# A four-layer network on one core: an int8-rounded layer's tiles written in line, layer 3's keys made once, and three attention loops in another order

### What is the reference?

```python
def activation_quant(x):                       # per token
    s = 127 / clip(max(abs(x), axis=-1), 1e-5)
    return clip(round(x * s), -128, 127) / s
h = silu(bit_linear(x, w_gate)) * bit_linear(x, w_up)      # 256 -> 1024
h = ln_weight * h * rsqrt(mean(h * h) + 1e-6)
return bit_linear(h, w_down)                               # 1024 -> 256; bit_linear rounds its input
```

### What was edited?

1. **Bit layer.** The hardware loop goes; the 8 tiles stand in line. TensorE makes the gate and up product two tiles ahead, and transposes a tile's result back one tile later. VectorE's queue for tile t is: norm weight and largest of t, `to_stream` of t-2, three small factors, `middle` of t+1, second rounding of t. The first rounding becomes a ScalarE operation, in place (`round_up`); two of the five small operations, the variance and `DQ2`, go to GpSimd, which now does three per tile. `lora_pe` moves from between the last tile's products to before the last but one down product.
2. **Layer 3.** The query heads are taken in another order, such that both groups of queries use the same group of keys. So keys are made once: three calls of `heads_pe`, `heads_act` and `rope_dve` per batch in place of four, and the reordering is done while the weights are loaded, by 29 DMAs in place of 2, all of which TensorE awaits. Some steps of the three engines change places.
3. **Layers 0 and 1.** Steps change places in the queues of TensorE, ScalarE and VectorE; no work is added or taken out.

```diff
 # layer 0's attention, TensorE, ScalarE, VectorE (per batch b)
+                    self.turn_pe(pe, b, 2)
                     self.mix_pe(pe, b, 0)
-                    self.turn_pe(pe, b, 2)
...
                     self.scores_t_pe(pe, b, 2)
+                    if b:
+                        self.out_pe(pe, b - 1)
                     self.mix_pe(pe, b, 1)
-                    if b:
-                        self.out_pe(pe, b - 1)
...
+                    self.units_exp_act(act, b, 0)
                     if b:
                         self.exp_act(act, b - 1, 3)
...
+                    if b:
+                        self.norm_dve(dve, b - 1, 0)
                     self.made_dve(dve, b, 0)
-                    if b:
-                        self.norm_dve(dve, b - 1, 0)
 # layer 1's attention, VectorE (per batch b)
+                    self.add_dve(dve, b, 0)
+                    self.max_dve(dve, b, 3)
+                    self.scan_dve(dve, b, 0, True, 1)
                     if b == 0:
                         self.gate_dve(dve, 2)
                         self.gate_dve(dve, 3)
-                    self.add_dve(dve, b, 0)
-                    self.max_dve(dve, b, 3)
-                    self.scan_dve(dve, b, 0, True, 1)
                     self.values_dve(dve, b)
+                    self.add_dve(dve, b, 1)
                     self.max_dve(dve, b, 4)
-                    self.add_dve(dve, b, 1)
...
 # layer 3's attention
+            def at(self, n):
+                return slice(4, 6) if n == 0 else slice(2 * n - 2, 2 * n)
...
-                        mm = pe.matmul(bank[j][:, at:at + T - q0], m[rows, GROUPS + g, k * P:k * P + P], m[rows, g, q0:T],
+                        mm = pe.matmul(bank[j][:, at:at + T - q0], m[rows, GROUPS + g // 2, k * P:k * P + P], m[rows, g, q0:T],
...
-                pe.wait_ge(attn_w["L3"], 32)
+                pe.wait_ge(attn_w["L3"], 16 * 29)
                 self.values_pe(pe, 0)
-                for n in range(4):
+                for n in range(3):
                     self.heads_pe(pe, 0, n)
...
                     if b:
-                        self.rope_dve(dve, b, 3)
+                        self.rope_dve(dve, b, 2)
                     scan_dve(dve, True, 0, o)
+                    if b:
+                        self.tail_dve(dve, b - 1)
+                    scan_dve(dve, True, 1, o)
                     if b + 1 < B:
                         self.rope_dve(dve, b + 1, 0)
-                    if b:
-                        self.tail_dve(dve, b - 1)
-                    scan_dve(dve, True, 1, o)
                     den_dve(dve, o)
+                    if b + 1 < B:
+                        self.rope_dve(dve, b + 1, 1)
                     for ch in range(KC):
                         inv_dve(dve, ch, o)
-                    if b + 1 < B:
-                        self.rope_dve(dve, b + 1, 1)
-                        self.rope_dve(dve, b + 1, 2)
                     gate_out_dve(dve, o)
 # Bit layer, TensorE
+            for t in range(TILES):
+                if t + 2 < TILES:
+                    gate_up(t + 2)
+                turn_q2(t)
+                if t:
+                    back(t - 1)
+                if t + 2 == TILES:
+                    pe.wait_ge(bit_mid, 2 * TILES)
+                    lora_pe(pe, 1)
+                down(t)
+            back(TILES - 1)
 # ScalarE
+            def round_up(t):
+                act.wait_ge(bit_norm, 5 * t + 5)
+                act.activation(scaled_flat, scaled_flat, ACT.Identity, scale=bstat[:, Q2, t:t + 1], bias=magic_c[:, 0:1]).then_inc(bit_q1, 1)
...
+                if t + 1 < TILES:
+                    squares(t + 1)
+                if t + 2 < TILES:
+                    silu(t + 2)
+                copy_q2(t)
+                if t + 1 < TILES:
+                    round_up(t + 1)
+                scale_back(t)
 # GpSimd (per tile)
+                pool.tensor_scalar(bstat[:, RSTD, t:t + 1], bstat[:, SQ, t:t + 1], 1e-6, None, ALU.add).then_inc(bit_var, 1)
...
+                pool.tensor_tensor(bstat[:, DQ2, t:t + 1], bstat[:, AMAX2C, t:t + 1], wq_stat[:, 2, 3:4], ALU.mult).then_inc(bit_dq, 1)
 # VectorE
+                dve.tensor_scalar(h2_bf[:, :], scaled_flat, -MAGIC, 127.0, ALU.add, ALU.min).then_inc(bit_q2, 1)
...
+            middle(0)
+            for t in range(TILES):
+                largest(t)
+                if t >= 2:
+                    to_stream(t - 2)
+                factors(t)
+                if t + 1 < TILES:
+                    middle(t + 1)
+                round_down(t)
             lora_dve(dve, 1)
+            to_stream(TILES - 2)
             to_stream(TILES - 1)
 # SyncE
-            sp.dma_start(w_attn[:, :, :], io["L3_w_attn"]).then_inc(attn_w["L3"], 16)
-            sp.dma_start(w_out[:, :, :], io["L3_w_out"]).then_inc(attn_w["L3"], 16)
+            for g in range(6):
+                at, odd = (g // 2 * C, g % 2) if g < 4 else (g * C - 2 * C, 0)
+                for kc in range(KC):
+                    sp.dma_start(w_attn[:, kc, g * P:g * P + P].rearrange("p (j e) -> p j e", e=SLOT),
+                                 io["L3_w_attn"][:, kc, at:at + C].rearrange("p (j r e) -> p r j e", r=2, e=SLOT)[:, odd])\
+                      .then_inc(attn_w["L3"], 16)
+            sp.dma_start(w_attn[:, :, 4 * C:5 * C], io["L3_w_attn"][:, :, 4 * C:5 * C]).then_inc(attn_w["L3"], 16)
+            for g in range(GROUPS):
+                for j in range(4):
+                    to, at = SLOT * j, SLOT * (2 * (j % 2) + g % 2)
+                    sp.dma_start(w_out[to:to + SLOT, g, :], io["L3_w_out"][at:at + SLOT, g // 2 * 2 + j // 2, :])\
+                      .then_inc(attn_w["L3"], 16)
```

More of the change, by code:

```diff
@@ L1476, in dve @@
                 self.values_dve(dve, 0)
-                for n in range(4):
+                for n in range(3):
                     self.rope_dve(dve, 0, n)
                 for b in range(B):
-                    o = self.made + b
                     if b + 1 < B:
                         self.gate_dve(dve, b + 1)
+                    o = self.made + b
                     if b:
@@ L2288, in build @@
         mid_flat = act_m[:, :, :].rearrange("p a b -> p (a b)")
-        AMAX, INV, DQ, DQ_G, DQ_U, SQ, VAR, RSTD, AMAX2, AMAX2C, INV2, Q2, DQ2 = range(13)
-        def tile_loop(eng, ahead, body):
-            ahead(0)
-            body(0, lambda: ahead(1))
-            with eng.Fori(0, TILES - 2) as i:
-                body(i + 1, lambda: ahead(i + 2))
-            body(TILES - 1, lambda: None)
+        scaled_flat = act_a[:, :, :].rearrange("p a b -> p (a b)")
+        AMAX, INV, DQ_G, DQ_U, SQ, RSTD, AMAX2, AMAX2C, INV2, Q2, DQ2 = range(11)
         BIT_BANKS = (0, 2, 6, 7)
@@ L2339, in gate_up, with turn_q2 @@
                         for kc in range(KC):
-                            mm = pe.matmul(bank[2 * n + half][:, :], hq_t[:, kc, DSZ(t * P, P)], w[:, kc, half * 512:half * 512 + 512],
+                            mm = pe.matmul(bank[2 * n + half][:, :], hq_t[:, kc, t * P:t * P + P], w[:, kc, half * 512:half * 512 + 512],
                                            start=(kc == 0), stop=(kc == KC - 1))
                         mm.then_inc(done, 1)
-            def tile(t, ahead):
-                if isinstance(t, int) and t == 0:
-                    turn_q(1)
-                    pe.wait_ge(bit_q_copied, 2)
-                ahead()
-                if isinstance(t, int) and t == TILES - 1:
-                    pe.wait_ge(bit_mid, 2 * TILES)
-                    lora_pe(pe, 1)
+            def turn_q2(t):
                 pe.wait_ge(bit_q2, t + 1)
@@ L2355, in tile, with down @@
                 mm.then_inc(bit_q2_turned, 1)
+            def down(t):
                 pe.wait_ge(bit_q2_copied, t + 1)
@@ L2359, in tile, with back @@
                 mm.then_inc(bit_down, 1)
+            def back(t):
                 pe.wait_ge(bit_scaled, t + 1)
-                if not (isinstance(t, int) and t == 0):
+                if t:
                     pe.wait_ge(bit_x, t)
@@ L2383, in squares @@
             def squares(t):
-                act.wait_ge(bit_mid, t * 2 + 2)
-                act.wait_ge(bit_q_copied, 2)
-                act.activation(h[:, 0, :], mid_flat, ACT.Square, accum_out=bstat[:, SQ, DSZ(t, 1)]).then_inc(bit_sq, 1)
-            def tile(t, ahead):
-                if isinstance(t, int) and t == 0:
-                    copy_q(1)
-                    squares(0)
-                ahead()
+                act.wait_ge(bit_mid, 2 * t + 2)
+                if t == 0:
+                    act.wait_ge(bit_q_copied, 2)
@@ L2484, in bit_dve @@
-            tile_loop(dve, middle, tile)
+            middle(0)
+            for t in range(TILES):
+                largest(t)
[5 more added lines that the diff above has]
+                round_down(t)
             lora_dve(dve, 1)
+            to_stream(TILES - 2)
             to_stream(TILES - 1)
```

164 lines of the change are left out of this document (87 added, 77 removed).

### What does the profiler show before the change?

One profiled execution on the slowest core, in us unless ns is written; L12 is line 12 of the kernel. 1 busy time (PEld: TensorE's weight loads), 2 busy tenths in 40 slices (PEclk: granted clock), 3 DMA queues, 4 the chain that ended last, 5 costly groups with the idle time before them and its releaser, 6 DMA issues.

```text
span 1107.0 us, 15031 instructions
## 1 busy us (share of the span) xinstructions
PE 938.4 (85%) x5555; PEld 690.8 (62%) x5556; DVE 846.0 (76%) x1387; ACT 477.5 (43%) x724; POOL 227.1 (21%) x260
## 2 busy tenths in 40 slices
PE   2898887898998978798888989966677888699998
PEld 1566655786776866565556767733346665568886
DVE  7898882479999994868877699988858988664444
ACT  4334434444434443345454534334535656533332
POOL 5222212122233330001030032200001222312220
PEclk9999999899999998779989999997868998999999
DMA  6000000333334320000000433330010000023331
GB/s 245 1 1 2 1 1 1 117 119 123 115 105 139 104 86 29 1 1 1 1 1 1 128 97 100 95 138 1 0 57 1 1 1 1 30 73 115 118 113 60
DMA packets 21284, 64.31 MB, mean 58 GB/s; under 512 B 3648, under 2 KB 4672, under 8 KB 20320
## 3 DMA queue, kind: packets, MB, share of 16 engines
q1 hardware_dynamic: 21216, 63.40, 17.2%
HBM read 60.63 MB, written 2.76 MB: 57 GB/s over the span
## 4 chain that ended last, share of the span: by engine, by line
PE 43%; DVE 39%; issue 10%; ACT 7%; DMA 1%; DVEq 0%; POOL 0%; SPq 0%; ACTq 0%
PE bank L1646 8%; PE bank L1648 7%; PE bank L1647 7%; DVE wkv_y L186 4%; DVE act_lo L1993 3%; DVE wkv_y L237 3%; PE bank L598 3%; DVE bank L1979 2%; DVE wkv_y L188 2%; DVE bank L1988 2%; PE bank L572 2%; DVE act_s L842 2%; PE bank L580 2%; DVE act_s L844 1%; PE bank L681 1%
## 5 line engine op out<-in xcount | busy, mean ns | idle before, releaser
L1646 PE MATMUL bank<-h_hi,w_gu_hi 128*128 128x512 f32 x416 | 168.0, 404 | 31.7 <-DVE act_lo L1993 26.2
L1648 PE MATMUL bank<-h_lo,w_gu_hi 128*128 128x512 f32 x416 | 164.8, 396 | 0.0
L1647 PE MATMUL bank<-h_hi,w_gu_lo 128*128 128x512 f32 x416 | 164.8, 396 | 0.0
L1793 ACT ACTIVATE act_s<-bank 128x512 f32<-128x512 f32 x104 | 61.8, 597 | 230.4 <-PE bank L1648 230.3
L1979 DVE TENSOR_TENSOR bank<-bank,c_rows 128x512 f32<-128x512 f32 x94 | 65.0, 692 | 83.1 <-PE bank L1648 83.0
L1646 PEld LDWEIGHTS bank<-h_hi,w_gu_hi 128*128 128x128 f32 x416 | 79.6, 191 | 60.4 <-issue 40.1
L1910 POOL TENSOR_TENSOR w_d_lo<-w_raw,w_d_hi 128x256 fp32r<-128x256 f32 x52 | 42.1, 810 | 287.4 <-ACT w_d_hi L1787 287.4
L719 ACT ACTIVATE probs<-bank 128x1536 f32<-128x1536 f32 (+1 forms) x32 | 53.1, 1660 | 106.9 <-PE bank L630 98.4
L1648 PEld LDWEIGHTS bank<-h_lo,w_gu_hi 128*128 128x128 f32 x416 | 79.8, 192 | 17.2
L1647 PEld LDWEIGHTS bank<-h_hi,w_gu_lo 128*128 128x128 f32 x416 | 79.7, 192 | 15.5
L1905 POOL TENSOR_TENSOR w_gu_lo<-w_raw,w_gu_hi 128x512 fp32r<-128x512 f32 x52 | 72.7, 1398 | 80.0 <-ACT w_gu_hi L1782 80.0
(11 more groups left out here) (335 smaller groups left out, 1863.8 us busy)
## 6 DMA issues: line engine op xcount, KB each, us to landing
w_raw<-in_L_w SPq DMA_DIRECT2D x52, 384.0 KB, 3.1
c_rows<-c_L SPq DMA_DIRECT2D x26, 512.0 KB, 3.6
w_attn<-in_L_w_attn SPq DMA_DIRECT2D x3, 1280.0 KB, 6.0
c_rows<-c_L SPq DMA_DIRECT2D x6, 448.0 KB, 3.6
c_rows<-c_L SPq DMA_DIRECT2D x6, 384.0 KB, 3.6
c_rows<-c_L SPq DMA_DIRECT2D x6, 320.0 KB, 3.5
w_out<-in_L_w_out SPq DMA_DIRECT2D x3, 512.0 KB, 7.3
c_rows<-c_L SPq DMA_DIRECT2D x6, 256.0 KB, 3.8
```

The lines of the kernel that those rows point to most:

```text
L1646: pe.matmul(o, w_hi, r_hi, start=start, stop=False)
L1647: pe.matmul(o, w_lo, r_hi, start=False, stop=False)
L1648: return pe.matmul(o, w_hi, r_lo, start=False, stop=stop)
L1793: act.activation(act_s[:, half, :], bank[2 * half][:, :], ACT.Silu).then_inc(self.silu, 1)
```

### How long did it take before?

| | before |
|---|---|
| median of 3 runs | 1104.59 us (1099.92 to 1109.98) |
| the profiled execution | 1109.45 us, its span 1107.0 us |
| TensorE busy with matmuls | 938.4 us, 85% of the span |
| VectorE | 846.0 us, 76% |
| ScalarE | 477.5 us, 43% |
| GpSimd | 227.1 us, 21% |
| chain that ended last | TensorE 43%, VectorE 39%, issue 10%, ScalarE 7% |

### What was expected?

VectorE was taken to bound the Bit layer's loop and layer 3, with no one bound overall. -10.3 - 0.9 + 0.5 - 11.5 - 1.2 - 1.2 = -24.6 us, scaled to the median: 1080 us, range 1067 to 1095.

### Faster or slower?

Run time went down by 2.4%.

The changed kernel takes 1078.74 us, the median of four runs (1071.3 to 1083.69), against 1103.91 of the kernel before: 25.2 us less, a ratio of 0.9756 with an interval of 0.9712 to 0.980 (the ratios here are taken from the single runs and are not the quotient of the two medians, which is 0.977). Measured once more beside its variants it had 1077.75 and 0.9733 (0.9691 to 0.9775). The forecast was 1080.

The account below looks back on a forecast made before the run.

Parts of the forecast that it names:

- The tile: Bit layer's loop: interval from middle to middle falls from 7.57 to 6.1 us in the mean, -10.3 us over seven intervals.
- the wait at the lower clock: Bit layer's loop: at 1.2 GHz VectorE waits about 2.2 us for TensorE's transposes before its addition.
- Rival 1: TensorE stays at the lower clock through the Bit layer's loop, every tile 7.9 us: 1094 us in all; chance 0.13.
- The rounding on ScalarE: Bit layer: the first rounding takes 1.055 us on ScalarE, hidden beside middle; if late, at most 1.06 us a tile.
- The tail: End of Bit layer, last middle to last addition: 15.4 to 14.5 us, -0.9, by removing rounding and small matmuls from the path.
- rival 2: TensorE's higher clock holds through the Bit layer's tail into layer 3: tiles 5.67, tail 12.4, total 1071 us; chance 0.10.
- GpSimd: Bit layer: 16 more small GpSimd operations slow VectorE by +0.5 us (0 to 2.7); moving two saves about 0.1 a tile.
- Layer 3: Attention of layer 3: four of 16 ropes go, 5.5 + 3.0 + 3.0, together -11.5 us (-5.9 to -12.9).
- The loads: Layer 3's weights in 29 pieces: 9.6 us of issues and 62 us of transfers, done by 801, hidden, no cost.
- Rival 4: Layer 3's 29 weight pieces land one after the other, so TensorE waits; up to 1121 us; chance 0.05.
- Layer 0: Attention of layer 0: output projection ahead of one mix, wait shorter by about 0.8, 0.4 back; three batches, -1.2 us.
- Layer 1: Attention of layer 1: two gate operations, 1.27 us, no longer precede the first batch's addition and values; -1.2 us.

Follow-up runs that it names:

- the Bit layer's part alone: The kernel before with only the Bit layer's edits of the change: 1092.14 us, ratio 0.9880 to the kernel before.
- the experiment above: The changed kernel with four more VectorE operations in each batch's first rope of layer 3, results unused: 1095.61 us, ratio 0.9896 to the kernel before.

### Why was the prediction right?

The forecast of 1080 us and its range hold. Its two large terms are right in cause and near in size: -10.7 with the tail and -11.5 were forecast, -13.3 and -12.3 measured, and both forecasts lie inside the measured intervals. Within them several terms were wrong, and that their errors left the total so near is partly luck: by the lengths in the profiles the Bit layer's part was undershot by 6 us (16.7 against 10.7).

1. **The tile.** Forecast 5.67 us at the higher clock, 7.9 at the lower, 6.1 in the mean. Measured: 4.61 and 5.35 for the first two intervals, which have no addition in them, then three of 5.48 or 5.49 and two of 6.28 and 6.66; 39.35 / 7 = 5.62 in the mean, 5.88 without the first two. VectorE's queue bounds it, as the rounding put back shows. The mis-sized term is the wait at the lower clock: 1.08 in one long tile and 0.78 in the other, in place of 2.2, because the clock was low for part of a tile only and the transposes were fast again. In the tile of 6.28 the late engine is ScalarE (757.37), held up by TensorE's transposes. Rival 1, a loop that stays low, did not come.
2. **The rounding on ScalarE** took 1.24, not 1.055, and was hidden in most tiles. In the last tile no `middle` stands beside it, and VectorE waits 1.31 (791.45) where its own pass took 0.75: more than the 1.06 that the forecast gave as the most.
3. **The tail** gave 3.5 in the profiles, not 0.9, and not for the reason given first. Up to the end of the last second rounding it takes 792.14 - 784.58 = 7.56 in place of 6.81: the second rounding of the tile before stands in it now, and the wait of 1.31 for ScalarE costs more than the pass did. From there to the last transposes it is 0.06 in place of 2.80, since the small matmuls are done by then. The transposes of the kernel before:

```profile
817.14 1.04 PE L2354 MATMUL bank<-ident_bf,probs 128*128 128x128 bf16 x8
```

   From these to the end it takes 4.25 in place of 5.75, at the higher clock. At that clock the small matmuls would have been in the way for some 0.4 us only (an estimate from 1.99 + 1.02 after a start at 811.73), so most of the 2.8 hangs on the clock as well. This is the part of rival 2 that came true: the clock there was 0.99 with the Bit layer's part alone too.
4. **GpSimd.** Forecast +0.5 for slowing VectorE and -0.1 a tile for what it takes over: both are nothing in this layer. The cost came in layer 3, where the forecast had none for the new order.
5. **Layer 3.** The gain in the profiles is 134.3 - 123.4 = 10.9 us: 6.8 up to the third gate (833.27 - 797.15 = 36.1 us after the first, against 866.49 - 823.59 = 42.9 in the kernel before), more than the upper bound of 6.3; 1.8 in the third interval (29.2 in the earlier trace rows, now 27.4); and 2.4 from the fourth gate on. For the last two 3.0 each was taken. The wait of 1.29 is not what is missing, for the kernel before has it too (870.14). What is missing is one operation of VectorE that the new order puts beside GpSimd's work. The kernel before, then the changed kernel:

```profile
823.59 0.69 DVE L1435 SCALAR_TENSOR_TENSOR hb<-hb,G 128x512 f32<-128x512 f32 x1 [0.69 <-ACT hb L1373]
...
870.14 1.48 DVE L1467 TENSOR_TENSOR probs<-bank,probs 128x512 f32<-128x512 f32 x2 [1.29 <-PE bank L1322]
...
885.16 0.43 DVE L235 TENSOR_SCALAR wkv_y<-wkv_y 128x512 f32<-128x512 f32 x1
```

```profile
855.10 1.51 DVE L235 TENSOR_SCALAR wkv_y<-wkv_y 128x512 f32<-128x512 f32 x1
854.60 1.72 POOL L266 TENSOR_TENSOR wkv_num<-wkv_num,wkv_y 128x512 f32<-128x512 f32 x1
```

   L235 takes 1.08 us more, and a rope of 2.84 (as priced for the experiment above) less 1.08 is the 1.8. In the four batches it takes 0.85, 1.51, 1.51 and 0.74, each time with an operation of GpSimd begun before it and each time ending 0.27 to 0.29 after that one; with none beside it, it takes 0.43, as in all four batches of the kernel before. It has one input tensor, so the forecast's condition of two inputs from memory was too narrow. Together this is 2.9 us, which a better place might give back; that was not tried.
6. **The loads.** 62 us of transfers and 9.6 of issues were forecast. SyncE's queue, and the page's landing times:

```profile
729.85 6.50 SPq L2569 DMA_DIRECT2D w_attn<-in_L_w_attn  x12
736.39 0.57 SPq L2572 DMA_DIRECT2D w_attn<-in_L_w_attn  x1
737.00 9.02 SPq L2576 DMA_DIRECT2D w_out<-in_L_w_out  x16
```

```profile
w_attn<-in_L_w_attn SPq DMA_DIRECT2D x12, 64.0 KB, 2.6
w_out<-in_L_w_out SPq DMA_DIRECT2D x16, 32.0 KB, 2.0
```

   The issues take 6.50 + 0.57 + 9.02 = 16.1 us, more than forecast, and a piece of these two groups lands in 2.0 to 2.6 (medians), beside the others; all is there by about 748, and the first projection at 797.99 waits for VectorE. The mean time of a packet on the queue was a bad price for packets of 128 bytes. Rival 4, one landing after the other, falls with some 50 us of room.
7. **Layer 0.** In the earlier trace rows the wait of 2.42 should have gone to 1.6:

```profile
129.63 0.88 DVE L866 SCALAR_TENSOR_TENSOR x<-bank,bias_attn,x 128x256 f32<-128x256 f32 x2 [1.89 <-PE bank L681]
```

   1.89, and from the first batch's addition to this one 129.63 - 91.50 = 38.1 us in place of 38.7. That is 0.6 a batch, about as forecast, for two batches; behind the third addition another 1.6 comes. From the first addition to the last it is 97.9 to 98.0 us in nine of the ten profiles with this reordering (100.3 in one) and 100.7 in three of the four without (99.1 in one): 2.7 us, where 1.2 were forecast. The time alone, -1.5 with an interval from -4.7 to +1.8, can't show it.
8. **Layer 1.** This step failed: the forecast -1.2 counted the two gates as gone from the path, and did not ask what is late next. By the waits above it is TensorE's transposes, for one of the swaps that were made together, and at the same granted clock the stage is as long as before.

### What carries over to other kernels?

Where one engine's queue has hardly a gap, a pass taken off it is worth its length, and so is a gap filled with work that stands behind it; both can be read from the timeline beforehand. A tiny operation that fits between two dependent ones is already free, so moving it to another engine brings nothing. And a swap is worth what the next late thing leaves of it: name that thing before counting the gain. A swap on one engine also changes what runs beside it on another: in layer 3 it put an operation of 0.43 us beside GpSimd's, where it took up to 1.51.

### What was not expected of the hardware?

The Bit layer's tail ran at 0.50 to 0.55 with the old loop, and mostly at 0.98 to 1.00 with the new one, though TensorE does no more work there. Three kernels of the new loop lost it (0.61, 0.64 and 0.76) after 3.07, 1.66 and 1.67 us without work, but two others kept it after the same 1.66, so what decides between them is open. Matmuls that only keep TensorE busy held the clock in the loop (0.97), but left the total as it was.

Where VectorE and GpSimd meet, the one that began first seems to go on and the other to wait: where VectorE's multiplication was first, GpSimd's variance ended 0.07 or 0.08 us after it; where GpSimd's operation was first, VectorE's L235 ended 0.27 to 0.29 after that. This holds in seven tiles and four batches of the changed kernel.
